# The last attention head keeps its far key chunks on VectorE and GpSimd, and the loads of a block's sums are issued one place later in the queue's order

**Trace summary.** How to read it: one execution, slowest core, us unless ns; L and a number is a source line. 1 busy time by engine, 2 the same in 40 slices (tenths; PEclk the granted TensorE clock), 3 DMA queues, 4 the chain that set the end, 5 groups by cost and what they waited for, 6 DMA issues and landing times. The chain is left out here.

```text
span 1364.5 us, 23703 instructions
## 1 busy us (share of the span) xinstructions
PE 1238.6 (91%) x7920; PEld 501.3 (37%) x7921; DVE 722.8 (53%) x1924; ACT 1040.4 (76%) x1403; POOL 640.0 (47%) x745
## 2 busy tenths in 40 slices
PE   7989999999999999999999999999969576789881
PEld 4722222222222222222222222222336365657540
DVE  5644545455454554545545444444344766676664
ACT  4579898998989989899898999999834333544532
POOL 3535454544545445445455544555015543325574
PEclk9989999999999999999999999999979887899986
DMA  8876677557766657666565855665753335558833
GB/s 209 292 185 152 165 165 226 129 150 224 168 164 135 163 133 179 165 152 163 133 161 152 177 110 120 148 137 119 166 142 116 109 120 178 166 179 247 256 120 98
DMA packets 123468, 220.79 MB, mean 162 GB/s; under 512 B 35216, under 2 KB 76816, under 8 KB 115088
## 3 DMA queue, kind: packets, MB, share of 16 engines
q1 hardware_dynamic: 115920, 201.19, 58.1%
q0 software_dynamic: 6144, 16.79, 3.8%
q10 hardware_dynamic: 1280, 1.25, 0.4%
HBM read 151.78 MB, written 71.57 MB: 164 GB/s over the span
## 5 line engine op out<-in xcount | busy, mean ns | idle before, releaser
L855 ACT ACTIVATE work<-ps 128x1024 f32<-128x1024 f32 (+1 forms) x1024 | 854.3, 936 | 66.9 <-PE ps L771 36.4
L787 PE MATMUL ps<-work 128*32 128x512 f32 x4096 | 547.4, 607 | 1.0
L626 POOL TENSOR_TENSOR work<-work 128x512 f32<-128x512 f32 x248 | 258.2, 1041 | 362.9 <-DVE work L668 361.4
L771 PE MATMUL ps<-Q_st,K_st 64*128 64x512 f32 x2048 | 386.8, 452 | 8.8 <-POOLq L616 5.3
L771 PEld LDWEIGHTS ps<-Q_st,K_st 64*128 64x128 f32 x2048 | 168.7, 185 | 450.4 <-ACT work L855 399.9
L660 DVE TENSOR_TENSOR ps<-ps,small 128x256 f32<-128x256 f32 (+1 forms) x512 | 184.5, 360 | 270.3 <-PE ps L771 270.1
L668 DVE TENSOR_SCALAR work<-ps 128x512 f32<-128x512 f32 x248 | 171.1, 690 | 206.5 <-PE ps L771 206.5
L628 POOL TENSOR_SCALAR work<-work 128x512 f32<-128x512 f32 x248 | 163.5, 659 | 21.7
L787 PEld LDWEIGHTS ps<-work 128*32 128x32 f32 x4096 | 81.8, 108 | 169.9 <-issue 169.9
L2287 POOL DMA_INDIRECT xT<-y_dram,decay x64 | 66.6, 1040 | 59.1 <-DMA xT<-y_dram,decay 29.8
L2269 POOL DMA_INDIRECT xs_dram<-part,decay x64 | 70.2, 1097 | 48.6 <-DMA xs_dram<-part,decay 20.3
(11 more groups left out here) (183 smaller groups left out, 1091.8 us busy)
## 6 DMA issues: line engine op xcount, KB each, us to landing
K_st<-halves_dram SPq DMA_DIRECT2D x248, 256.0 KB, 6.0
Q_st<-halves_dram SPq DMA_DIRECT2D x248, 128.0 KB, 6.2
halves_dram<-work SPq DMA_DIRECT2D x56, 512.0 KB, 3.9
work<-xs_dram SPq DMA_DIRECT2D x96, 128.0 KB, 2.6
y_dram<-work SPq DMA_DIRECT2D x48, 256.0 KB, 2.7
work<-in_L_attn_x SPq DMA_DIRECT2D x16, 512.0 KB, 5.2
sums_dram<-work SPq DMA_DIRECT2D x32, 256.0 KB, 7.7
halves_dram<-K_st SPq DMA_DIRECT2D x8, 512.0 KB, 4.4
```

Of the source, the lines that this page charges most:

```text
L626: nc.gpsimd.tensor_tensor(p, p, p, ALU.mult).then_inc(s_["far_sq"], 1)
L771: m = nc.tensor.matmul(ps[:, half_of(turn, s, k) + c % 2], K_st[tile, par, a, kt * P:(kt + 1) * P], Q_st[tile, par, a, half * CH:(half + 1 ...
L787: m = nc.tensor.matmul(ps[STRIP * c:STRIP * (c + 1), ACC + par], Vg[:, par, kt], probs[:, probs_of(turn, s), chunk(c)], start=s == 0, stop ...
L855: nc.scalar.activation(probs[:, probs_of(turn, s), chunks[0] * CH:(chunks[-1] + 1) * CH], src, ACT.Exp, scale=SCALE).then_inc(s_["exp_done ...
```

**Timings so far.**

| what | value |
|---|---|
| median time of 3 runs | 1372.25 us |
| the profiled execution's own time | 1368.08 us |
| its span in the profile | 1364.5 us |
| TensorE busy | 1238.6 us (91%) |
| ScalarE busy | 1040.4 us (76%) |
| VectorE busy | 722.8 us (53%) |
| GpSimd busy | 640.0 us (47%) |
| ScalarE exponentials, L855, x1024 | 854.3 us, 936 ns each |
| TensorE products, L787, x4096 | 547.4 us, 607 ns each |
| TensorE scores, L771, x2048 | 386.8 us, 452 ns each |

**Task.**

```python
q, k, v = x @ W_q, x @ W_k, x @ W_v
latent_kv = (k + v) @ W_down_kv
k_rec, v_rec = heads(latent_kv @ W_up_k), heads(latent_kv @ W_up_v)      # 16 heads of 16
scores = einsum("bhqd,bhkd->bhqk", heads(q), k_rec) / sqrt(256)
scores = scores * exp(-0.01 * abs(t[:, None] - t[None, :]))
attn = softmax(scores) ; out = (attn @ v_rec) @ W_o
...
# feed-forward: 2 shared experts (middle 128), and the best 2 of 16 routed ones (middle 64)
out = sum_n silu(x @ wg_s[n]) * (x @ wu_s[n]) @ wd_s[n]
weights, indices = top_k(softmax(x @ router_w), 2)
out = out + sum_e comb[:, e] * (silu(x @ wg_r[e]) * (x @ wu_r[e])) @ wd_r[e]
...
x = x + layernorm(attention(layernorm(x)))
x = x + layernorm(feed_forward(layernorm(x)))
```

**Modification.** In the last head the far chunks go the way of the other heads: VectorE reads them, GpSimd squares and shifts them, ScalarE skips them, and TensorE waits for them. GpSimd now does two small pieces of the first block's normalisation (`first_factors`, `second_factors`) ahead of the far chunks of steps 13 and 15. In the list `ORDER`, "LA" n+1 is taken from its place and put straight behind "Y" n, for all n. Around block 6 this is what differs for SyncE: the old order was "LA" 7, "P" 0,-1 (which fetches pair 3), "P" 0,0 (which fetches pair 4), "Y" 6, and the new one has "LA" 7 behind both "P" steps. The fetch of pair g waits until pair g-3 has been transposed.

```diff
--- before.py
+++ after.py
@@ -644,8 +644,12 @@
                         wait(pool, "prep_sb", PREPS)
                         nc.gpsimd.tensor_tensor(after_bd, bound[:, 0:1], bound[:, 1:2], ALU.mult)
                         nc.gpsimd.partition_all_reduce(bound_all, bound, P, bass.bass_isa.ReduceOp.max).then_inc(bd_all, 1)
-                        first_block["first_factors"](pool, 0)
-                        first_block["second_factors"](pool, 0)
+                        for s in range(NSTEP):
+                            if s == 13:
+                                first_block["first_factors"](pool, 0)
+                            if s == 15:
+                                first_block["second_factors"](pool, 0)
+                            far_probs(turn, n, s, order)
             pairs(pool, pair)
 
         @block.vector
@@ -710,7 +714,7 @@
                     n = it * 2 + par
                     idle = ACC + 1 - par
                     for s, kt in enumerate(NATURAL if first and par == 0 else MIXED):
-                        if kt in FAR_CHUNK and not (last and par):
+                        if kt in FAR_CHUNK:
                             read_far(first, 2 * third + par, n, s, kt)
                         mask(2 * third + par, n, s, kt)
                         if s == 2 and not (first and par == 0):
@@ -802,9 +806,9 @@
                         if first and par == 0 and s and s % CT == 0:
                             pe.wait_ge(late_keys[s // CT], 16 * 8)
                         for k in range(2):
-                            scores(first, turn, n, s, k, order, not end)
+                            scores(first, turn, n, s, k, order, True)
                         if s >= 2:
-                            products(turn, n, s - 2, order, not end)
+                            products(turn, n, s - 2, order, True)
                         elif not (first and par == 0):
                             products((turn - 1) % (2 * RING), n - 1, NSTEP - 2 + s, NATURAL if first else MIXED, True)
                         if par == 0 and prep:
@@ -828,7 +832,7 @@
                                     first_block["router"](pe, 0, first_block["T2"] + k)
             pairs(pe, pair)
             for s in (NSTEP - 2, NSTEP - 1):
-                products((B * H - 1) % (2 * RING), B * H - 1, s, MIXED, False)
+                products((B * H - 1) % (2 * RING), B * H - 1, s, MIXED, True)
             first_block["router"](pe, 0, first_block["LG"])
 
         @block.scalar
@@ -849,7 +853,7 @@
                                 wait(act, "sc_ps", n * NHALF + 2 * s + k + 1)
                             if k == 0 and not (first and tiles_done(n, s) <= 0):
                                 wait(act, "pv_done", tiles_done(n, s))
-                            chunks = [c for c in (2 * half, 2 * half + 1) if (last and par) or c != FAR_CHUNK.get(kt)]
+                            chunks = [c for c in (2 * half, 2 * half + 1) if c != FAR_CHUNK.get(kt)]
                             bank = half_of(turn, s, k) + chunks[0] % 2
                             src = ps[:, bank:bank + len(chunks)].rearrange("p a b -> p (a b)")
                             nc.scalar.activation(probs[:, probs_of(turn, s), chunks[0] * CH:(chunks[-1] + 1) * CH], src, ACT.Exp,
@@ -1757,6 +1761,9 @@
     ORDER += sums(7) + stats(7) + [("F3", 7), ("AD", 6)] + norm(7) + sums(8) + stats(8) + [("F3", 8), ("AD", 7)] + norm(8) + [("AD", 8)]
 
 
+    if by_rows:
+        kept = [step for step in ORDER if step[0] != "LA"]
+        ORDER = [later for step in kept for later in ([step, ("LA", step[1] + 1)] if step[0] == "Y" else [step])]
     ORDER = ([("DN", 0)] if by_rows else []) + [step for part_ in ORDER for step in ([part_, ("RD", 0)] if part_ == ("CA", 0) and by_rows else [part_])]
     uses = {"T1": () if by_rows else (T1, T1 + 1), "Y": (Y, Y + 1), "T2": (T2, T2 + 1), "LG": (LG,), "RK": (RK,)}
     ROUTED_FIRST = range(Y if by_rows else T1, RK)
```

**Effect.** About level: a run takes 0.34% more time than it did.

The kernel with the change takes 1378.36 us (median of 20 runs, 1373.66 to 1383.32), the kernel before, in 20 runs beside it, 1373.7 us. The ratio is 1.0034, 95% interval 1.002 to 1.0048. The forecast was 1364 us.

A forecast was written before the change was run, and what follows sets the result against it. It took ScalarE's wide exponentials to pace the last head's steps and the late fetch of pair 3 to idle TensorE. Sum: 1372.25 - 1.5 - 7 = 1363.8 us, predicted as 1364 us, range 1358 to 1371.

The forecast's parts named there:

- the shorter steps of the last head: Last head: without the eight far chunks on ScalarE, about nine steps give back 0.17 us each, 1.5 us.
- the earlier fetch: Around block 6: pair 3's fetch goes out some ten microseconds earlier, TensorE's 9.60 us wait vanishes; gain 7 us.
- What VectorE and GpSimd take over is not on the path.: Last head: the path at its end is the first block's normalisation; far pieces lie mostly under GpSimd's powers; net nothing.
- 0.2 us against the far pieces: End of the last head: cost counted for the two far pieces that fall into the first block's normalisation, 0.2 us.
- a shorter last exponential: Last head: gain of 0.2 us, taken to cancel the 0.2 us cost of the far pieces.
- The way it could end on the other side: Pair 3's gain lost again at pair 5, and the first block's normalisation pushed back: 1374 us.
- a new wait at pair 5: Pair 5's fetch still stands behind the sums of block 7, so the gain at pair 3 could be lost there.
- 2 us from the first block's normalisation: Last head: the far pieces could push the first block's normalisation back by 2 us.

The follow-up runs named there:

- The two parts measured alone: Against the kernel before: the last head's far chunks changed without the moved loads, 1383.78 us; the moved loads without the last head's change, 1364.29 us.

**Why the prediction was wrong.**

It forecast 1364 us, 8.5 us faster from the shorter steps of the last head (1.5 us) and the earlier fetch (7 us), and the kernel came out 4.7 us slower (1378.36 against 1373.7 us).

**The main cause** is GpSimd's reduction over all partitions, which stands at the start of the last head ahead of the moved work. In the trace of the change it takes 0.37 us and comes with two holes, 5.90 us ahead of it and 7.16 us behind it. Before the change nobody needed GpSimd for 19.80 us behind it. The change put the last head's far chunks on the same engine behind it: the first square began 13.6 us after the small product that precedes the reduction (960.91 to 974.54), although what it reads had been ready since 962.44 us. TensorE waited 11.17 us for it and its shift, every other engine ran dry, and three groups of matmuls then took 5.07 us instead of 2.87 us at a lower granted clock. That is 13.4 us. With a plain copy in place of the reduction and all else as changed, the kernel took 1364.54 us, 13.8 us less than the full change and 8.4 us less than the kernel before beside it (1372.92 us). With the reduction done twice in a row the second followed the first within 0.5 us, and there was still one hole on each side: the holes come with the change to this instruction and back, and not with each call. What GpSimd does in them stays open.

- **"What VectorE and GpSimd take over is not on the path."** This is the step that failed: the sum puts this work at nothing, and it cost 13.4 us at the first far square. It looked for delays only at the end of the head, at the first block's normalisation. What GpSimd does ahead of the first far square was left out, although the trace of before shows the reduction with 6.72 us of "issue" in front of it. The hole behind it could not be seen there as such, since GpSimd's next instruction waited for VectorE anyway.
- **1.5 us from shorter steps in the last head.** The text takes 0.17 us a step for nine steps; its rows give 0.18 us (1.83 less 1.65), which would be 1.6 us. The steps did get shorter: without the reduction they took 1.66 us instead of 1.83 us, and block 0's product started 1.2 us earlier. But of that only 0.2 us was left at the transposes behind block 0's normalisations. The sum set 0.2 us against the far pieces and took it back with a shorter last exponential. Mis-sized here is that 0.2 us: VectorE's first normalisation of block 0 ran beside a GpSimd square and its shift and took 2.46 us instead of 1.38 us, 1.08 us more. With the reduction out the full change is level with the moved loads alone (1364.54 and 1364.29 us). The Trainium skill's page "SBUF — State Buffer", section "SBUF: two separate sides", says that the pair of ports which VectorE and GpSimd share is an exclusive lock: whichever starts first, a GpSimd operation or a VectorE operation in a two-port mode, holds it for its whole instruction and the other waits; a VectorE operation with two inputs in SBUF counts too, against a GpSimd operation that reads SBUF. The trace fits: the square began at 985.40 us, the normalisation at 985.46 us, and the first of its four pieces took 1.12 us instead of 0.41 us. Whether those pieces ran in a two-port mode no trace shows, and no run took the square away from that place alone, so this part is read from traces and not tested by itself.
- **7 us from the earlier fetch of pair 3, for which TensorE had waited 9.60 us.** This was right. With the loads moved alone the kernel took 1364.29 us against 1372.92 us, 8.6 us faster (interval 5.8 to 12.2 us). The wait of 9.60 us is gone, and from the scaling of block 6's sums to its normalisation it is 16.9 us instead of 24.5 us, 7.6 us less. In the full change the same stretch takes 16.9 us too. As the text said, the normalisation of block 6 then follows its statistics directly: 4.2 us after their start instead of 11.7 us.
- **The way it could end on the other side.** The text named a new wait at pair 5 and 2 us from the first block's normalisation. Neither came: from 1100 us on TensorE waited at most 0.3 us for a fetched pair in the full change, and with the copy in place the transposes behind the normalisations came 0.2 us earlier than before. What decided it, the reduction in GpSimd's queue in front of the far squares, was not among the risks.

The two parts measured alone, 10.9 us slower and 8.6 us faster, give 2.3 us slower; together 4.7 us were measured, with an interval of 2.7 to 6.6 us. The intervals of the parts (7.8 to 15.8 us slower, 5.8 to 12.2 us faster) are wide enough to hold the difference, and no run separates it further.

**What to carry to other kernels.**

When work is moved to an engine that is idle on average, read that engine's instructions in order at the place where the work goes in: what stands in front of the first moved piece decides, not the busy share. A reduction of 0.37 us held GpSimd for 13.6 us here, from the operation ahead of it to the one behind it, so it belongs where nobody needs the engine for that long. A hole behind such an instruction can be hidden in a trace when the next operation waits for something else anyway. When one queue serves two chains, a load that waits for a late product should be issued behind those that are ready.

**What the runs showed of the hardware.**

- GpSimd stood still ahead of the reduction over partitions in all five traces that have it, for 5.90 to 7.44 us. In the three in which work was ready behind it, another 6.75 to 7.16 us passed behind it before the next two-input operation. Two reductions in a row began 0.47 us apart and had one hole on each side of the pair. With a copy in their place both holes were gone. Not every change of operation costs this: in the kernel before, the first indirect DMA that GpSimd issues follows a two-input operation after 0.21 us. The Trainium skill's page "GPSIMD Engine Reference", section "Instruction dispatch", says that the first call of a freshly loaded kernel pays about 6 us for loading its code, without an instruction in the profile. The hole in front has about that size; that code is loaded in it, or in the hole behind, no run here shows.
- Three operations took 0.85 to 1.08 us longer beside one of the other engine: VectorE's four pieces of a normalisation 2.46 us against 1.38 us beside a GpSimd square and its shift, VectorE's scaling of 128x1024 values 2.09 us against 1.21 us beside a square, and GpSimd's shift of that square 1.47 us against 0.62 us beside the same scaling.
- After 11.17 us without work TensorE ran at a granted clock of 0.50: eight products took 1.94 us instead of 1.07 us. The 16 matmuls of block 4's product took 3.70 us in four traces, 5.39 us in one and 6.64 us in one, where the granted clock was 0.57; these last two have the same order of work behind attention as two of the four.
